# Quantised self attention on eight cores: the cross queries' first product moved from step 5 to step 0 of a batch, identity products added in the first batch

**Profile.** One profiled execution on the slowest core, in us unless ns is written; L12 is line 12 of the kernel. 1 busy time (PEld: TensorE's weight loads), 2 busy tenths in 40 slices (PEclk: granted clock), 3 DMA queues, 4 the chain that ended last, 5 costly groups with the idle time before them and its releaser, 6 DMA issues. The chain is left out here.

```text
span 887.5 us, 15403 instructions; the slowest of 8 cores (876.7 to 887.5 us)
## 1 busy us (share of the span) xinstructions
PE 800.6 (90%) x5794; PEld 460.3 (52%) x5794; DVE 468.0 (53%) x860; ACT 396.2 (45%) x660; POOL 201.5 (23%) x397
## 2 busy tenths in 40 slices
PE   6998999999998998998889997999988999998885
PEld 4554643333353444444545555667575466756663
DVE  5657476888815578878577734214432131134521
ACT  1221246888875657676047784111511211121640
POOL 1003254666314000010097611001010000201000
PEclk9999986999996779999999999999997599979987
DMA  6600000000000000000000070303042040500000
GB/s 181 144 1 1 0 2 2 1 2 2 2 1 1 1 1 1 2 1 1 1 15 19 20 261 1 142 3 107 1 175 85 1 141 1 167 1 1 1 1 15
DMA packets 15366, 33.36 MB, mean 38 GB/s; under 512 B 7744, under 2 KB 11360, under 8 KB 14784
## 3 DMA queue, kind: packets, MB, share of 16 engines
q1 hardware_dynamic: 14720, 30.91, 11.2%
q10 hardware_dynamic: 576, 1.48, 0.6%
HBM read 30.98 MB, written 0.33 MB: 35 GB/s over the span
## 5 line engine op out<-in xcount | busy, mean ns | idle before, releaser
L1769 DVE TENSOR_REDUCE max_all<-units 128x4 f32<-128x1024 f32 (+1 forms) x120 | 144.1, 1202 | 39.5 <-PE units L1591 19.6
L1739 ACT ACTIVATE l0s_statistics_E<-units,scalars 128x512 f32<-128x512 f32 x160 | 105.2, 689 | 27.5 <-PE units L1614 26.4
L2083 ACT ACTIVATE l0s_apply_E<-units,scalars 128x1024 f32<-128x1024 f32 x80 | 87.8, 1114 | 30.2 <-PE units L1973 29.7
L2171 DVE TENSOR_SCALAR l0s_apply_E_int<-l0s_apply_E 128x1024 bf16<-128x1024 f32 x80 | 57.7, 723 | 38.0 <-ACT l0s_apply_E L2083 38.0
L1614 PE MATMUL units<-l0s_statistics_shifted,arena 32*128 32x256 bf16 x320 | 61.5, 284 | 8.4 <-ACT l0s_statistics_E L1739 8.3
L1200 PE MATMUL units<-l0s_wqkv_sb,project_turned 128*128 128x320 f32 x192 | 59.4, 452 | 2.8 <-DMA l0s_wqkv_sb<-in_l0s_wqkv 1.4
L1739 ACT ACTIVATE l0c_statistics_E<-units,scalars 120x512 f32<-120x512 f32 x80 | 51.9, 686 | 15.2 <-PE units L1611 15.0
L1627 PE MATMUL units<-l0s_statistics_E,l0s_statistics_ones 128*32 128x256 f32 x640 | 54.7, 417 | 0.7 <-ACT l0s_statistics_E L1739 0.4
L1200 PEld LDWEIGHTS units<-l0s_wqkv_sb,project_turned 128*128 128x128 f32 x192 | 35.3, 194 | 22.4 <-issue 8.0
L174 PE MATMUL units<-ident_sb 128*128 128x128 f32 x280 | 39.6, 290 | 4.4 <-PEq L727 2.6
L2001 PE MATMUL units<-l0s_apply_E_int,l0s_apply_V 128*32 128x256 bf16 x320 | 35.0, 303 | 7.4 <-DVE l0s_apply_E_int L2171 3.9
(11 more groups left out here) (435 smaller groups left out, 1500.7 us busy)
## 6 DMA issues: line engine op xcount, KB each, us to landing
arena<-in_l0f_w SPq DMA_DIRECT2D x1, 3840.0 KB, 13.7
weights<-in_l1f_w SPq DMA_DIRECT2D x1, 3840.0 KB, 13.9
x_sb<-in_x SPq DMA_DIRECT2D x1, 1600.0 KB, 13.6
arena<-in_l0f_w SPq DMA_DIRECT2D x1, 1600.0 KB, 16.8
weights<-in_l1f_w SPq DMA_DIRECT2D x1, 1600.0 KB, 16.9
l0s_wqkv_sb<-in_l0s_wqkv ACTq DMA_DIRECT2D x3, 480.0 KB, 8.5
ctx_blocks<-l0c_statistics_k_rows SPq DMA_DIRECT2D x28, 37.5 KB, 2.0
x_sb<-in_x SPq DMA_DIRECT2D x3, 320.0 KB, 5.6
```

What stands on the lines that cost most here:

```text
L1739: nc.scalar.activation(E[0:key_parts, m % E_UNITS, 0:cols], exp_bank(m)[0:key_parts, 0:cols], ACT.Exp, scale=S[0:key_parts, SCORE:SCORE + ...
L1769: nc.vector.tensor_reduce(G.max_all[:, i * HALVES:(i + 1) * HALVES, AT_ONCE * p:AT_ONCE * (p + 1)] .rearrange("p t h -> p h t"), scores_of ...
L2083: nc.scalar.activation(E[0:kk, n % BUFFERS], unit(n)[0:kk, :, 0:KT * N], ACT.Exp, scale=S[0:kk, SCORE:SCORE + 1]).then_inc(exp_ready.sem, 1)
L2171: nc.vector.tensor_scalar(E_int[0:kk, n % BUFFERS].rearrange("p a n -> p (a n)"), E[0:kk, n % BUFFERS].rearrange("p a n -> p (a n)"), MAGI ...
```

**Starting point.**

| what | value |
|---|---|
| time, median of 3 | 889.21 us (888.65 to 890.42) |
| profiled execution, its own time | 889.28 us |
| its span (slowest core, 6) | 887.5 us; the cores 876.7 to 887.5 us |
| TensorE busy | 800.6 us (90%) |
| VectorE busy | 468.0 us (53%) |
| ScalarE busy | 396.2 us (45%) |
| GpSimd busy | 201.5 us (23%) |
| granted TensorE clock, mean of the span | 0.927 on core 6, 0.942 on core 7 |

**Computes.**

```python
def fq_sym(x, bits=8):            # step from the maximum over the whole tensor
    qmax = 2.0 ** (bits - 1) - 1.0
    delta = jnp.maximum(jnp.max(jnp.abs(x)), 1e-08) / qmax
    return jnp.clip(jnp.round(x / delta), -qmax - 1.0, qmax) * delta
def attention(x, ctx, Wq, Wk, Wv, Wo, bo, heads):      # 20 heads of 16
    q, k, v = fq_sym(x @ Wq), fq_sym(ctx @ Wk), fq_sym(ctx @ Wv)
    scores = jnp.einsum('bhnd,bhmd->bhnm', q, k) * dh ** (-0.5)
    w = fq_zero(jax.nn.softmax(scores, axis=-1))
    out = jnp.einsum('bhnm,bhmd->bhnd', w, v)
    return out.transpose(0, 2, 1, 3).reshape(b, n, c) @ Wo + bo
# x is (8, 256, 320), ctx is (8, 120, 192)
x = x + attention(layer_norm(x), layer_norm(x), Wq1, Wk1, Wv1, Wo1, bo1, heads)
x = x + attention(layer_norm(x), ctx, Wq2, Wk2, Wv2, Wo2, bo2, heads)
x = x + geglu_ff(layer_norm(x), Wff1, bff1, Wff2, bff2)
```

**Patch.** The cross query of the first half of the rows ("Q", 0) goes from step 5 to step 0, with its lag of two batches; the turned queries of the next batch ("q", 0) go from step 6 to step 5, and ("Q", 1) from step 7 to step 6. Unread identity products are added: 8 before the wait for the shifts, 3 after the first turned queries, 5 ahead of the first turned norm, 3 at the query steps of batch 0, and 4 instead of 2 where batch 0 has no side work. The last holds for the context attention too.

```diff
-WARM_REDUCED, WARM_MISSING, WARM_LATENT = 7, 3, 2
+WARM_REDUCED, WARM_MISSING, WARM_LATENT = 7, 3, 4
+WARM_SHIFTS, WARM_TURN, WARM_TURNED_NORM, WARM_LIGHT = 8, 3, 5, 3
...
-        USES = {1: [("q", 1)], 2: [("out", 0)], 3: [("q", 2)], 4: [("out", 1)], 5: [("Q", 0)], 6: [("q", 0)],
-                7: [("Q", 1)], 8: [("xT", 0), ("xT", 1)]}
+        USES = {0: [("Q", 0)], 1: [("q", 1)], 2: [("out", 0)], 3: [("q", 2)], 4: [("out", 1)], 5: [("q", 0)],
+                6: [("Q", 1)], 8: [("xT", 0), ("xT", 1)]}
...
                     banks.wait_free(pe, m)
+                    if (i, kind, c) == (0, "xT", 0):
+                        for _ in range(WARM_TURNED_NORM):
+                            nc.tensor.matmul(banks[m][:, 0:128], G.ident[:, :], G.ident[:, :], start=True, stop=True)
...
                         context(n, G.psum[:, 2048 + n * 512:2560 + n * 512]).then_inc(context_ready, 1)
+                    P.warm_bank(pe, 0, WARM_SHIFTS)
                 else:
                     P.warm_bank(pe, 0, WARM_SHARED)
                 pe.wait_ge(*shifts_ready.at(0, 1))
                 bank_use(0, "q", 0)
+                if own_kv:
+                    P.warm_bank(pe, 0, WARM_TURN)
...
                     if p not in USES and i == 0:
                         warm(WARM_LATENT)
+                    elif own_kv and i < 1 and (p not in USES or USES[p][0][0] == "q"):
+                        warm(WARM_LIGHT)
```

**Estimate beforehand.** TensorE was taken to set the pace in the eight batches of ten steps. Terms: -10 (batch 0) - 5 (second stretch) + 6 (waits) + 1 (drain) + 3 (context attention) = -5 us, so 884.5 us, range 872 to 901.

**Effect.** The edit cost 3.8% of the run time.

| | before | after |
|---|---|---|
| time, median | 889.49 us | 923.38 us (922.47 to 924.86, 4 runs) |
| ratio | 1 | 1.0382, 95% interval 1.0363 to 1.0402 |
| spans of the cores | 876.7 to 887.5 us | 907.2 to 920.7 us |
| granted clock, mean of core 6 | 0.927 | 0.915 |
| TensorE busy | 800.6 us | 825.2 us |

The change makes the kernel 3.8% slower. The runs of before are those beside the changed kernel on its chip, so their median differs a little from the table ahead.

The account below looks back on a forecast made before the run.

Parts of the forecast that it names:

- the strongest way to the other side: New cross-query wait, near 2 us every batch, lowers the clock; three or four 5 us stretches bring 900 us; slower: 0.37.
- the drain: Work behind the last scores: 1 us lost there through the change.
- 1.5 us or more: Wait for VectorE's second half of the turned norm, ahead of the 2.08 us of query products moved to step 0.
- the cross query would wait for VectorE: At step 0 TensorE is ready at 385.91 us, the turned norm's second half at 387.66: 1.5 us or more.
- The price of the waits: Cross query's new wait against the old 0.71 us wait: 1.0 us lost in each of six batches, 6 us.
- the old wait of 0.71 us: TensorE's wait before the products of weights and values at 388.70 us, expected to go with the move.
- The gain in batch 0: Identity products fill gaps in batch 0 and part of batch 1, at clock 0.50 from 271.6 us: 10 us saved.
- the second stretch: Half clock at 312 to 322 us, its gaps filled by the identity products: 5 us saved.
- The products in the context attention: Two more products in each of six steps, 12 x 0.31 us = 3.7 us, about 3 counted as loss.

**Why the prediction was wrong.**

The measured cause of the loss, first. The cross query of the first half of the rows, put at step 0 of a batch, waits 1.89 us for the second half of the turned norm that VectorE writes. Together with 1.21 us before the norm's own transposes this takes TensorE's granted clock from 1.00 to 0.50 in six batches (five on two of the cores), mostly for 10 to 13 us each time. With unread identity products in these two waits, and nothing else changed, the kernel took 891.64 us instead of 923.38: the clock is 31.7 us of the loss. The waits as such are 11.3 us (891.7 us against about 880.4 for the added identity products with the old order). The identity products of the change gave back 8.7, against the kernel before. These three differences add up to the whole by their making; what bears them out is the length of the stage itself, which the cores of a kernel share within 2 us (within 8 in the changed one, 192.2 to 199.7):

| kernel | time | first scores to last cross query, median of 8 cores |
|---|---|---|
| before | 889.49 us | 165.2 us |
| added identity products, old order | about 880.4 us | 154.6 us |
| the change | 923.38 us | 198.5 us |
| the change, both waits filled | 891.64 us | 167.6 us |

With the cross query's wait alone filled the kernel took 901.64 us, with the norm's alone 916.85: the long wait is the larger part of it. In the stage of the table the products give 10.6 us, the waits take 13.0 and the clock 30.9. Behind it the rest of the kernel takes from 449 to 462 us on the single cores of these kernels, with falls of the clock in later blocks, so the totals of single cores say little.

**The step that failed: the fall of the clock was kept out of the sum.** The prediction had it as the strongest way to the other side, three or four stretches at some 5 us each for 900 us, and its sum had no term for it. The price was right and the number of falls was not: the clock falls in six batches and costs 4.6 us of the 23.9 of a batch (19.3 us with the waits filled). Up to the last scores that is 26.1 us over all (173.9 against 147.8 us, medians of the cores), and the drain adds 4.6: from its last scores to its last cross query it took 24.3 us, against 19.7 with the waits filled. The trace of before had the evidence: the clock went down after 1.99 us idle, and once more after 1.24, before the transposes of the norm (1.38 us where they take 0.88 at full clock):

```profile
311.46 1.38 PE L1025 MATMUL units<-ident_sb,l0s_apply_xn 128*128 128x128 f32 x6 [1.24 <-DVE l0s_apply_xn L283]
312.77 0.60 PE L1973 MATMUL units<-l0s_apply_q_turned,arena 32*128 32x256 bf16 x4
```

The prediction itself put "1.5 us or more" of new idle time into each batch. A wait as long as one that had brought the clock down belongs in the sum, once per batch; it was treated as a chance.

**That the cross query would wait for VectorE** was right, with the place and nearly the size. From the old timeline: data at 387.66 us, reader free at 385.91, so 1.75 us; measured 1.89. Moving the first cross query alone to step 0 gave 924.90 us, so this one move is the loss; the other two moves cost nothing that shows.

**The price of the waits was put at half.** The prediction took 1.0 us a batch, by setting the old wait of 0.71 us against the new one. Measured with the clock held: 19.3 - 17.35 = 1.9 us. The 1.21 us before the transposes of the norm was not in the sum at all. Steps 5 to 8 had lost a product of 2.08 us from TensorE, which so comes to the transposes 6.8 us after the start of the second output product instead of 8.75 (312.47 - 305.64, 383.75 - 375.00), while VectorE starts to write the norm after 7.0 us now and after 6.8 before (312.60 - 305.64, 381.81 - 375.00). The two new waits, 3.1 us, stand against three old gaps, 1.33 us. The drain was put at 1 us; with the waits filled it took 19.7 us against 16.6 before, so 3.1.

**The gain in batch 0 was nearly right, that of the second stretch less than half.** From the first scores to the output product of batch 1, core 6 took 28.9 us before (269.9 to 298.8) and 20.2 us after (259.8 to 280.0): 8.7 us, where 10 were predicted. (The half clock began there at about 270.8 us, a little ahead of the 271.6 us that the prediction read.) The second stretch at half clock, 10 us from 312 us on, had been read on core 6 alone and put at 5 us; cores 0, 3 and 4 had only one of some 3.4 us. With the identity products alone, the stage behind batch 0 got some 2 us shorter (10.6 us in all, 8.8 of them in batch 0, medians of the cores). On every core a short fall of the clock was left, on core 0 (0.83 in 312 to 322 us) right behind gaps of 0.33, 0.29 and 0.71 us that the old order makes in each batch. So the products' net gain was 8.7 us in the time, where -10 - 5 + 3 = -12 stood.

**The products in the context attention** cost what was predicted: the ten exponentials start over 8.9 to 9.8 us on the eight cores before and over 10.9 to 12.5 us after, in the median 2.9 us more, against 3 in the sum.

The Trainium skill, page "TensorE: Matmul & The Clock Gate", section "Why this matters for your kernels", advises: "No PE-idle gaps >~3µs between matmul bursts". By that rule alone none of the gaps in these batches, the longest 1.89 us, would have lowered the clock, and the time would have been near the 891.64 us of the filled kernel. The traces do not bear it out as a safe limit: with gaps of 1.21 and 1.89 us the clock fell in the last five batches of every core, and with the longer gap filled and that of 1.21 us left (901.64 us) still in every second batch of the slowest core. The same page of the Trainium skill, section "A second HAM failure mode: psum-queue depth-cycling", tells of a kernel in which frequent short idles between groups of matmuls made the clock swing between its two levels. This trace shows such a swing, 1.00 and 0.50 in each of these batches.

**What to carry to other kernels.**

When work is moved to an earlier place on the busiest engine, look up in the old timeline when the other engine finishes what it reads: an engine with even load still waits if the reader gets ahead of its producer. Then count each new gap twice on TensorE, once as the wait and once as the clock it may cost; here the second was 2.4 times the first (4.6 against 1.9 us a batch), and unread products in the gap told the two apart in one run. Load that leaves some steps also opens gaps there, so check both ends of a move.

**What the runs showed of the hardware.**

- More instructions on the busiest engine made the kernel faster: 152 more matmul instructions (6028 against 5876) and 31.7 us less, because they stood only in waits.
- A fall can start behind short gaps: gaps of 0.33, 0.29 and 0.71 us within 3 us preceded one, though the same gaps passed in other batches at full clock. A gap of 1.89 us, too, passed at full clock on two cores in their first such batch. What decides was not tried.
- Once down, the clock stayed at half for 10 us though TensorE was busy all the time (10.00 of the 10 us from 318 to 328 on core 6), and on five other cores for 13 us with one wait of 1.2 us in them. The fall cost 4.6 us a batch.
- The longer stretch did not cost more: on core 0 it began before the cross query's wait, which shrank from 1.89 to 1.19 us, and the batch took 23.9 us as on core 6.
